# Summing a tile's eight slots on VectorE by three additions of neighbouring words instead of one strided reduction

## What was changed

Each tile's sum becomes three additions. Slots 4 to 7 are added to slots 0 to 3 in place (512 columns), then slots 2 and 3 to 0 and 1 (256), then slot 1 to slot 0 with the result in `x2_k` (128). A new semaphore orders the three.

```diff
+        x2_paired = sem("x2_paired")
...
-                dve.tensor_reduce(x2_k[:, n % X2R, :], sums[:, n % NJ].rearrange("p s o -> p o s"),
-                                  AX.X, ALU.add).then_inc(x2_ready, 1)
+                tile = sums[:, n % NJ]
+                dve.tensor_tensor(tile[:, 0:MB, :], tile[:, 0:MB, :], tile[:, MB:2 * MB, :], ALU.add).then_inc(x2_paired, 1)
+                dve.wait_ge(x2_paired, 2 * n + 1)
+                dve.tensor_tensor(tile[:, 0:2, :], tile[:, 0:2, :], tile[:, 2:4, :], ALU.add).then_inc(x2_paired, 1)
+                dve.wait_ge(x2_paired, 2 * n + 2)
+                dve.tensor_tensor(x2_k[:, n % X2R, :], tile[:, 0, :], tile[:, 1, :], ALU.add).then_inc(x2_ready, 1)
```

## What the kernel has to compute

```python
B, M, D = 512, 40, 16
e = jnp.stack([tbl_0[ids[:, 0]], ..., tbl_39[ids[:, 39]]], axis=1)      # 512 x 40 x 16
x = e
for k in (k0, k1, k2):                                                  # k0: 128x40x40, k1, k2: 128x128x40
    x = jnp.einsum('bhd,bmd,ohm->bod', x, e, k)
    outputs.append(jnp.sum(x, axis=-1))
z = jnp.concatenate(outputs, axis=1)
h = jnp.concatenate([z, dense_ctx], axis=1)
h = jnp.maximum(h @ W_top1 + b_top1, 0.0)
h = jnp.maximum(h @ W_top2 + b_top2, 0.0)
y = h @ W_top3
```

## Baseline

| | |
|---|---|
| time, median of 3 runs | 713.47 us (713.31 to 713.76) |
| profiled execution, its own time | 713.96 us |
| its span | 712.0 us |
| TensorE busy | 667.6 us (94%) |
| VectorE busy | 531.9 us (75%) |
| GpSimd busy | 466.4 us (66%) |
| ScalarE busy | 441.0 us (62%) |
| the strided sum of eight slots, 64 times | 127.3 us, 1989 ns each |
| VectorE's multiply-add of 128 columns, 1152 times | 318.7 us, 341 ns each |
| GpSimd's addition of 512 columns, 224 times | 288.7 us, 1292 ns each |
| granted TensorE clock, mean | 0.998 |

### One profiled run, no edit

The page is one execution under the profiler, slowest core; times in us unless marked ns, Lnnn a source line. Parts: engine busy times, 40 slices in busy tenths (PEclk is TensorE's granted clock), DMA queues, the critical chain, the costliest instruction groups (busy, mean ns, idle before and its releaser), DMA issues.

```text
span 712.0 us, 10301 instructions
## 1 busy us (share of the span) xinstructions
PE 667.6 (94%) x2645; PEld 485.5 (68%) x2645; DVE 531.9 (75%) x1373; ACT 441.0 (62%) x1540; POOL 466.4 (66%) x406
## 2 busy tenths in 40 slices
PE   0899999999999999999999989999999999999998
PEld 0576767767676767676777766776767676767776
DVE  2567879798787878787964658878878787989910
ACT  1275857667676758586743555776767685858801
POOL 5768685868687777868582474486877777545610
PEclk9999999999999999999999999999999999999999
DMA  7232246332322222222223002223222122210000
GB/s 227 48 83 53 77 134 187 92 84 50 81 51 49 59 51 81 49 78 53 82 50 85 1 18 49 71 50 85 49 72 50 38 82 50 70 46 2 0 1 0
DMA packets 54762, 45.20 MB, mean 63 GB/s; under 512 B 35129, under 2 KB 37809, under 8 KB 54449
## 3 DMA queue, kind: packets, MB, share of 16 engines
q1 hardware_dynamic: 48659, 39.75, 20.1%
q0 software_dynamic: 5632, 1.33, 2.2%
q10 hardware_dynamic: 414, 3.48, 1.5%
HBM read 9.31 MB, written 0.00 MB: 13 GB/s over the span
## 4 chain that ended last, share of the span: by engine, by line
PE 38%; POOL 32%; issue 13%; DVE 11%; ACT 5%; DMA 1%; POOLq 0%; SPq 0%; ACTq 0%; DVEq 0%
POOL rows_in L701 20%; POOL sums L726 13%; PE ps_y L317 8%; PE ps_y L319 7%; PE ps_y L318 7%; DVE x_k L482 7%; PE ps_z L348 5%; PE ps_x L300 4%; PE ps_tail L328 4%; DVE sums L473 2%; ACT scaled L567 2%; ACT sums L567 2%; DVE x_lo L508 1%; PE ps_z L386 1%; DVE prod L503 1%
## 5 line engine op out<-in xcount | busy, mean ns | idle before, releaser
L726 POOL TENSOR_TENSOR sums<-sums,scaled 128x512 f32<-128x512 f32 x224 | 288.7, 1292 | 163.0 <-ACT scaled L567 151.3
L473 DVE SCALAR_TENSOR_TENSOR sums<-ps_y,x_g,sums 128x128 f32<-128x128 f32 x1152 | 318.7, 341 | 81.0 <-PE ps_y L319 74.0
L317 PE MATMUL ps_y<-k_hi,x_hi 128*128 128x512 f32 x640 | 305.2, 477 | 5.2 <-DVE x_lo L508 5.2
L567 ACT ACTIVATE scaled<-ps_y,x_g 128x128 f32<-128x128 f32 x896 | 248.1, 403 | 84.5 <-PE ps_y L319 82.6
L319 PE MATMUL ps_y<-k_hi,x_lo 128*128 128x512 f32 x640 | 252.9, 395 | 0.0
L318 PE MATMUL ps_y<-k_lo,x_hi 128*128 128x512 f32 x640 | 252.6, 395 | 0.0
L567 ACT ACTIVATE sums<-ps_y,x_g 128x128 f32<-128x128 f32 x512 | 148.0, 385 | 125.2 <-PE ps_y L319 114.1
L701 POOL DMA_INDIRECT rows_in<-table,idx x176 | 176.8, 1005 | 43.0 <-issue 30.0
L482 DVE TENSOR_REDUCE x_k<-sums 128x128 f32<-128x1024 f32 x64 | 127.3, 1989 | 44.8 <-issue 38.1
L317 PEld LDWEIGHTS ps_y<-k_hi,x_hi 128*128 128x128 f32 x640 | 120.2, 188 | 56.1 <-issue 16.9
L318 PEld LDWEIGHTS ps_y<-k_lo,x_hi 128*128 128x128 f32 x640 | 120.5, 188 | 43.0 <-issue 16.4
(11 more groups left out here) (64 smaller groups left out, 160.5 us busy)
## 6 DMA issues: line engine op xcount, KB each, us to landing
second<-x_t SPq DMA_DIRECT2D x108, 240.0 KB, 3.3
first<-x_t SPq DMA_DIRECT2D x45, 80.0 KB
rows_in<-table,idx POOLq DMA_INDIRECT x176, 2.4
gram<-k ACTq DMA_DIRECT2D x1, 2560.0 KB, 14.2
k_sb<-k SPq DMA_DIRECT2D x1, 2560.0 KB, 10.0
x_t<-x_t SPq DMA_DIRECT2D x28, 80.0 KB
blocks<-x_g SPq DMA_DIRECT2D x128, 10.0 KB
x_t<-rows_in SPq DMA_DIRECT2D x28, 27.5 KB
```

The source lines that it names most:

```text
L317: pe.matmul(y[:], hi, k1_hi[:, ks], start=True, stop=False)
L473: dve.scalar_tensor_tensor(out=acc, in0=y, scalar=s, in1=acc, op0=ALU.mult, op1=ALU.add).then_inc(mac_done, 1)
L567: ins = act.activation(dst[:, i * H:(i + 1) * H], ps_y[q % YR][:, i * H:(i + 1) * H], ACT.Copy, scale=x0_g[:, g % GR * DG + j, n * MB + i: ...
L726: pool.tensor_tensor(dst, dst, scaled[:, add % SR, :], ALU.add).then_inc(pool_added, 1)
```

## Timing with the edit

The edit cost 15.0% of the run time.

The changed kernel takes 821.25 us (median of 4 runs, 817.49 to 823.02) against 713.48 us before: ratio 1.150, 95% interval 1.146 to 1.154. The direction was forecast; the size, 24.5 us of 107.8, was not, and the time lies far above the range.

What follows compares the result with a forecast made beforehand. The prediction took TensorE, busy 667.6 of 712.0 us, to bound the kernel. Growth of its two waits for VectorE, 24 and 1.5 us on 713.5, summed to 739 us; it predicted 738 us, range 718 to 754.

Steps and rivals of the forecast that it cites:

- direction: Whole kernel: slower by over 0.2%, chance 0.89; within 0.2%, 0.03; faster by over 0.2%, 0.08.
- mechanism: VectorE's additions with both operands in SBUF sit out GpSimd's additions there, 1.35 us for the first one.
- the forecast of 2.8 to 5.2 us: Tile's sum at the gram wait: one hold gives 2.8 us, three about 5.2 us, against 1.95 us before.
- each engine holds the other off: VectorE and GpSimd adding in SBUF: each delays the other, read from a product taking 1.77 us instead of 0.68.
- The gram wait: TensorE's wait for a tile's sum before the gram matmul: 12 waits, 2 us more each, 24 us.
- The x_lo wait: TensorE's wait for x_lo at a group's first bank: 15 waits, 0.1 us more each, 1.5 us.
- The way to the other side: Short VectorE additions slip between GpSimd's, or losses fall into GpSimd's waits; both TensorE waits shrink up to 0.5 us each, near 705 us.

## Afterwards

### Why the prediction had the mechanism and direction right and the size wrong

**The main cause.** VectorE's new additions read both operands from SBUF while GpSimd adds in SBUF too, and there each is held until a GpSimd addition ends. The three take 0.68, 0.42 and 0.29 us undisturbed, but 1.32, 1.37 and 1.23 us in the median. This happens where TensorE waits for the result. Of the 64 of each, 41, 34 and 34 are held, and each of these ends about 0.56, 0.28 and 0.15 us after the end of a GpSimd addition. With GpSimd's additions cut to seven short ones of four columns (the rest of its sums left out) none was held (at most 0.70, 0.46 and 0.32 us), and the three additions ran 3.6 us faster than the strided sum beside the same short ones, 696.8 against 700.3 us; beside full ones they are 107.8 us slower. The Trainium skill, "SBUF — State Buffer", section "Who interferes with whom", says that a VectorE instruction with two SBUF inputs contends with a GpSimd instruction that reads SBUF, and that `tensor_reduce` on this chip does not. The traces agree: the strided reduction took 1.90 to 2.04 us in all 64 sums of the kernel before, those beside queued GpSimd additions among them.

**The mechanism was forecast** from one product with both operands in SBUF, which took 1.77 us beside a GpSimd addition and 0.68 us without. The forecast of 2.8 to 5.2 us for the sum that TensorE's gram matmul (the one with `blocks`) waits for holds as well: 4.36 us. (By the prediction's own figures three holds of 1.35 us on 1.45 us make 5.5 us, not 5.2, and its sum is 739 us where it says 738.) That each engine holds the other off could not be read from that product, beside which GpSimd kept its 1.29 us; the changed kernel shows it, mostly at GpSimd's gathers.

**The step that failed is the sum.** It priced the growth of two waits of TensorE: 12 waits for a tile's sum before the gram matmul at 2 us more each, 24 us, and 15 waits for x_lo at 0.1 us more each, 1.5 us. The traces give 42.1, 27.9 and 38.7 us for three terms, 108.7 of the 108.9 us by which the span grew:

- *The gram wait*, the one for a tile's sum, was priced at 24 us and measured at 42.1 (11.1 to 53.2 us). Four waits that the kernel before did not have, all in the last group, make 4.7 us. The 12 others grew by 37.4 us, about 3.1 us each instead of 2 (0.91 to 4.08 us at a typical one): 2.4 us from the longer sum, and 0.7 us because the sum starts later against TensorE's work. The later start goes with GpSimd being slowed: with the strided sum merely done twice for two tiles of a group GpSimd was not slowed, the sum did not start later and the typical wait was 2.72 us; with only the first addition GpSimd was slowed as much as by three, and the sum started as late.
- *The x_lo wait* was priced at 1.5 us and measured at 27.9 (5.2 to 33.1 us). The prediction supposed that this sum would about lose its gain. But GpSimd additions stand beside it too, so it is held three times and takes 4.03 us from start to end instead of 2.04, and TensorE waits 2.27 us for the bank behind it instead of 0.27. The trace before showed these additions (one of 1.29 us and three queued ones of 4.17 us beside the 2.04 us sum); the prediction did not read them.
- *The clock* was no term at all, and cost 38.7 us of longer matmuls. After an idle stretch of about 4 us TensorE's granted clock is 0.57 over the next 4 us, and 0.50 inside them (351 to 353 us), the lower of its two levels (1.2 of 2.4 GHz); the mean fell from 0.998 to 0.946. With 15 added matmuls before the second tile's gram matmul in 15 of the 16 groups, where the long wait is, about 25 of the 38.7 us came back, and the clock was 0.981; since those matmuls take some 10 us more than the waiting that they replace, the time fell only from 821.3 to 807.5 us. The two levels are what the Trainium skill, "TensorE: Matmul & The Clock Gate", section "What's actually happening", describes; the trace agrees.

**Dose and length.** With only the first, largest addition, and a strided sum of the remaining four slots, the kernel took 746.1 us: that costs 32.1 us, against 107.8 with three. With no such addition at all but the strided sum done twice for the two tiles that TensorE waits for, it took 787.6 us. So lateness at these two places is enough for 74 us, clock included. Against that run the changed kernel has another 34 us. Its sum is longer still, by 0.6 us at the gram wait, and GpSimd is slowed by 1 us in a group, which the first addition alone already does. How the 34 us divide between the two is read from traces and not isolated by a run.

**The way to the other side** that the prediction named, additions slipping in between GpSimd's for a time of 705 us, did not happen: with full additions queued, each of the three took 1.2 to 1.7 us in the two sums read closely, the one before the gram matmul and the one ahead of x_lo.

### What to carry to other kernels

On VectorE beside a GpSimd that adds in SBUF, count holds, not columns. Here an addition of 128 columns with both operands in SBUF cost about as much as one of 512 while GpSimd was adding (1.23 and 1.32 us in the median), and splitting one instruction with one operand into three with two opened three holds where there was none. Read, for every place where TensorE waits for VectorE, what GpSimd is doing at that moment, and price each place by itself. When a change opens waits of some microseconds in a kernel whose TensorE is 94% busy, add a term for the matmuls behind them at the lower clock; here it was nearly as large as the growth of the gram wait (38.7 against 42.1 us).

### What the runs showed of the hardware that was not expected

- GpSimd pays little for what VectorE pays much. Its four queued additions took 5.60 us beside VectorE's three and 5.40 us beside the strided sum, though the three need 1.39 us by themselves.
- GpSimd's gathers are held as well, although they are no additions: on average 1054 ns instead of 1005 over 176 (1057 with only the first addition, 1004 with the strided sum done twice), and one that began 0.10 us after the start of a VectorE addition of 0.69 us took 1.47 us, where the median is 0.99.

```profile
376.72 0.69 DVE L484 TENSOR_TENSOR sums<-sums 128x512 f32<-128x512 f32 x1 [0.59 <-issue]
```
```profile
376.82 1.47 POOL L706 DMA_INDIRECT rows_in<-table,idx  x1 [0.18 <-issue]
```
